# The experts' first layer with weights stationary and a turned result

### Which function is being tuned?

```python
def _L0_ffn_ref(x, Wg, bg, W1, b1, W2, b2):
    gate_scores = jax.nn.softmax(jnp.einsum('btd,de->bte', x, Wg) + bg, axis=-1)
    top1_idx = jnp.argmax(gate_scores, axis=-1)
    top1_mask = jax.nn.one_hot(top1_idx, NUM_EXPERTS, dtype=x.dtype)
    top1_weight = jnp.sum(gate_scores * top1_mask, axis=-1, keepdims=True)
    h = jax.nn.silu(jnp.einsum('btd,edh->bteh', x, W1) + b1)
    o = jnp.einsum('bteh,ehd->bted', h, W2) + b2
    return jnp.sum(o * top1_mask[..., None], axis=2) * top1_weight
...
x = _layernorm(x + _L0_attn_ref(x, L0_attn_W_qkv, L0_attn_W_out), axis=-1)
x = _layernorm(x + _L0_xattn_ref(x, ctx_1024, ...), axis=-1)
x = _layernorm(x + _L0_ffn_ref(x, L0_ffn_Wg, ...), axis=-1)
```

### What was edited?

The first layer swaps its operands: blocks of 128 columns of the expert's first matrix are the stationary operand and the 128 turned rows move, so the result lies with the hidden index on partitions, as the second layer needs it. The turns of the result, their two PSUM banks and the copies out of them go. ScalarE copies the expert's first matrix (2 x 1024 values per partition) to `w1now`, one of two places, two tiles ahead. The bias lies one value per partition and block instead of as a row that is spread over all partitions. Bias and Silu are done in two halves, and the row turn is moved behind the whole first layer.

```diff
 
         @block.scalar
         def _(act):
-            act.dma_start(b1[:, :, :], d["b1"].partition_broadcast(P)).then_inc(b_in, 16)
+            act.dma_start(b1[:, :, :], d["b1"]).then_inc(b_in, 16)
             act.wait_ge(less_ready, 1)
             act.activation(p[:, :, :], p[:, :, :], ACT.Exp).then_inc(exp_ready, 1)
             act.wait_ge(b_in, 16)
@@ -1380,30 +1380,29 @@
 
         xs = place(4, ROW)
         xsT = place(2, KT, P)
-        hid = place(2, FF)
-        hT = place(FF // P, P)
+
+        hid = place(2, FF // P, P)
         y = place(DM)
         r = place(DM)
         fo = place(2, DM)
         ident = place(P)
         b2 = place(E, DM)
+        w1now = sb("w1now", [P, 2, KT, FF])
...
 
-            def up(t, q, e, c, fresh=False):
-
-                if c == 0:
-                    pe.wait_ge(w_in, 32 * e + 32)
-                    pe.wait_ge(xt_ready, t + 1)
-                    if not fresh:
-                        pe.wait_ge(pre_ready, t - 1)
-                for i in range(KT):
-                    mm = pe.matmul(HP[q % 2][:, c * 512:(c + 1) * 512], xsT[:, q % 2, i, :],
-                                   w1[:, e, i, c * 512:(c + 1) * 512], start=(i == 0), stop=(i == KT - 1))
-                if c == 1:
-                    mm.then_inc(hp_ready, 1)
+            def up(t, q, fresh=False):
+
+                pe.wait_ge(w1_now, t + 1)
+                pe.wait_ge(xt_ready, t + 1)
+                if not fresh:
+                    pe.wait_ge(pre_ready, 2 * t - 2)
+                for j in range(FF // P):
+                    for i in range(KT):
+                        mm = pe.matmul(HP[q % 2][:, j * P:(j + 1) * P], w1now[:, q % 2, i, j * P:(j + 1) * P],
+                                       xsT[:, q % 2, i, :], start=(i == 0), stop=(i == KT - 1))
+                    if j % 4 == 3:
+                        mm.then_inc(hp_ready, 1)
 
             def expert(t):
                 return pe.value_load(tile_e[0:1, bass.ds(t, 1)], min_val=0, max_val=E - 1)
 
             turn_x(0, 0, 1, fresh=True)
             turn_x(1, 1, 1)
-            for c in range(2):
-                up(0, 0, expert(0), c, fresh=True)
+            up(0, 0, fresh=True)
 
             def tile(m, k):
 
 
                 t, q, first = 4 * m + k, k % 4, isinstance(m, int) and k == 0
                 if not is_last(m, k):
-                    e_next = expert(t + 1)
-                    up(t + 1, (q + 1) % 4, e_next, 0, fresh=first)
+                    up(t + 1, (q + 1) % 4, fresh=first)
                 e = expert(t)
-                pe.wait_ge(act_ready, t + 1)
-                for bank in range(2):
-                    if not first:
-                        pe.wait_ge(hs_ready[bank], t)
-                    for i in range(4):
-                        j = 4 * bank + i
-                        mm = pe.transpose(HT[bank][:, i * P:(i + 1) * P], hid[:, q % 2, j * P:(j + 1) * P], ident[:, :])
-                    mm.then_inc(ht_ready[bank], 1)
+                pe.wait_ge(w_in, 32 * e + 32)
                 if loads_ahead(m, k):
                     turn_x(t + 2, (q + 2) % 4, m + (k + 2) // 4 + 1)
-                if not is_last(m, k):
-                    up(t + 1, (q + 1) % 4, e_next, 1)
                 if not first:
                     pe.wait_ge(y_ready, t)
                 for j in range(FF // P):
                     if j % 4 == 0:
-                        pe.wait_ge(hs_ready[j // 4], t + 1)
-                    mm = pe.matmul(YP[:, 0:DM], hT[:, j, :], w2[:, e, j, :], start=(j == 0), stop=(j == FF // P - 1))
+                        pe.wait_ge(act_ready, 2 * t + 1 + j // 4)
+                    mm = pe.matmul(YP[:, 0:DM], hid[:, q % 2, j, :], w2[:, e, j, :], start=(j == 0), stop=(j == FF // P - 1))
                 mm.then_inc(yp_ready, 1)
 
             tiles(pe, tile)
@@ -1541,13 +1529,32 @@
             act.wait_ge(x_in[1], 16)
             act.dma_start(b2[:, :, :], d["b2"].partition_broadcast(P)).then_inc(b2_in, 16)
 
+            def silu(t, q):
+                for c in range(2):
+                    act.wait_ge(pre_ready, 2 * t + c + 1)
+                    at = hid[:, q % 2, 4 * c:4 * c + 4, :]
+                    act.activation(at, at, ACT.Silu).then_inc(act_ready, 1)
+
+            def first_weights(t, q, fresh=False):
+
+                e = act.value_load(tile_e[0:1, bass.ds(t, 1)], min_val=0, max_val=E - 1)
+                act.wait_ge(w_in, 32 * e + 32)
+                if not fresh:
+                    act.wait_ge(hp_ready, 2 * t - 2)
+                for i in range(KT):
+                    ins = act.activation(w1now[:, q % 2, i, :], w1[:, e, i, :], ACT.Copy)
+                ins.then_inc(w1_now, 1)
+
+            first_weights(0, 0, fresh=True)
+            first_weights(1, 1, fresh=True)
+            silu(0, 0)
+
             def tile(m, k):
                 t, q = 4 * m + k, k % 4
-                act.wait_ge(pre_ready, t + 1)
-                act.activation(hid[:, q % 2], hid[:, q % 2], ACT.Silu).then_inc(act_ready, 1)
-                act.wait_ge(ht_ready[0], t + 1)
-                act.activation(hT[:, 0:4, :], HT[0][:, :].rearrange("p (j i) -> p j i", i=P),
-                               ACT.Copy).then_inc(hs_ready[0], 1)
+                if loads_ahead(m, k):
+                    first_weights(t + 2, (q + 2) % 4)
+                if not is_last(m, k):
+                    silu(t + 1, (q + 1) % 4)
 
             tiles(act, tile)
 
@@ -1564,8 +1571,12 @@
 
             def biased(t, q):
                 e = expert(t)
-                dve.wait_ge(hp_ready, t + 1)
-                dve.tensor_tensor(hid[:, q % 2], HP[q % 2][:, :], b1[:, e, :], ALU.add).then_inc(pre_ready, 1)
+                for c in range(2):
+                    dve.wait_ge(hp_ready, 2 * t + c + 1)
+                    dve.tensor_tensor(hid[:, q % 2, 4 * c:4 * c + 4, :],
+                                      HP[q % 2][:, c * 512:(c + 1) * 512].rearrange("p (j i) -> p j i", i=P),
+                                      b1[:, e, 4 * c:4 * c + 4].unsqueeze(2).to_broadcast([P, 4, P]),
+                                      ALU.add).then_inc(pre_ready, 1)
 
             turned(0, 0)
             turned(1, 1)
@@ -1574,12 +1585,10 @@
             def tile(m, k):
                 t, q = 4 * m + k, k % 4
                 step.start(2 * t)
-                dve.wait_ge(ht_ready[1], t + 1)
-                dve.tensor_copy(hT[:, 4:8, :], HT[1][:, :].rearrange("p (j i) -> p j i", i=P)).then_inc(hs_ready[1], 1)
+                if not is_last(m, k):
+                    biased(t + 1, (q + 1) % 4)
                 if loads_ahead(m, k):
                     turned(t + 2, (q + 2) % 4)
-                if not is_last(m, k):
-                    biased(t + 1, (q + 1) % 4)
                 e = expert(t)
                 if isinstance(m, int) and k == 0:
                     dve.wait_ge(b2_in, 16)
@@ -1642,7 +1651,7 @@
             token_groups(nc, sem, d, OT, g_in, in_ready, x2r, logits)
         w1 = ctx.enter_context(nc.sbuf_tensor("w1", [P, E, KT, FF], F32))
         w2 = ctx.enter_context(nc.sbuf_tensor("w2", [P, E, FF // P, DM], F32))
-        b1 = ctx.enter_context(nc.sbuf_tensor("b1", [P, E, FF], F32))
+        b1 = ctx.enter_context(nc.sbuf_tensor("b1", [P, E, FF // P], F32))
         w_in = sem("e_w_in")
         route(nc, sem, d, x2r, logits, tile_e, XS, w1, w2, b1, w_in)
         experts(nc, sem, d, x2r, XS, tile_e, w1, w2, b1, w_in, out)
@@ -1662,7 +1671,7 @@
         "xattn_b_q": i["L0_xattn_b_q"].reshape(KT, P).T, "xattn_b_k": i["L0_xattn_b_k"].reshape(KT, P).T,
         "xattn_b_v": i["L0_xattn_b_v"], "xattn_b_out": i["L0_xattn_b_out"],
         "ffn_Wg": i["L0_ffn_Wg"], "ffn_bg": i["L0_ffn_bg"], "ffn_W1": i["L0_ffn_W1"],
-        "ffn_b1": i["L0_ffn_b1"], "ffn_W2": i["L0_ffn_W2"], "ffn_b2": i["L0_ffn_b2"],
+        "ffn_b1": i["L0_ffn_b1"].reshape(E, FF // P, P).transpose(2, 0, 1), "ffn_W2": i["L0_ffn_W2"], "ffn_b2": i["L0_ffn_b2"],
     }
```

More of the change, by code:

```diff
@@ L1395, in experts @@
         HP = [ctx.enter_context(nc.psum_tensor(f"HP{i}", [P, FF], F32)) for i in range(2)]
-        HT = [ctx.enter_context(nc.psum_tensor(f"HT{i}", [P, 512], F32)) for i in range(2)]
         XP = ctx.enter_context(nc.psum_tensor("XP", [P, 512], F32))
@@ L1402, in experts @@
         xp_ready, xt_ready = sem("e_xp"), sem("e_xt")
+        w1_now = sem("e_w1_now")
         hp_ready, pre_ready = sem("e_hp"), sem("e_pre")
         act_ready = sem("e_act")
-        ht_ready = [sem("e_ht0"), sem("e_ht1")]
-        hs_ready = [sem("e_hs0"), sem("e_hs1")]
         yp_ready, y_ready = sem("e_yp"), sem("e_y")
```

### What did one profiled run look like?

How to read it: one execution, slowest core, us unless ns; L and a number is a source line. 1 busy time by engine, 2 the same in 40 slices (tenths; PEclk the granted TensorE clock), 3 DMA queues, 4 the chain that set the end, 5 groups by cost and what they waited for, 6 DMA issues and landing times. The chain is left out here.

```text
span 1917.4 us, 58909 instructions
## 1 busy us (share of the span) xinstructions
PE 1697.4 (89%) x24330; PEld 1246.1 (65%) x24331; DVE 1156.5 (60%) x2279; ACT 771.6 (40%) x1679; POOL 498.4 (26%) x652
## 2 busy tenths in 40 slices
PE   6999999999999999999999499998998508999996
PEld 4777666776667666776677367776776305776774
DVE  4767666766667666767676256666666403455553
ACT  3555454555545454555555113333333201222221
POOL 1111131211131111312120124443443261333332
PEclk8999999999999999999999699999999759999999
DMA  8434344342434333443434211111110366001110
GB/s 245 111 85 112 80 109 106 92 103 77 110 97 116 77 99 94 117 99 90 104 82 96 79 55 56 56 56 56 56 56 1 131 232 215 30 29 33 33 33 13
DMA packets 110256, 168.70 MB, mean 88 GB/s; under 512 B 15016, under 2 KB 75767, under 8 KB 109784
## 3 DMA queue, kind: packets, MB, share of 16 engines
q1 hardware_dynamic: 104472, 146.37, 28.2%
q0 software_dynamic: 5280, 13.80, 2.2%
q10 hardware_dynamic: 288, 5.24, 0.6%
HBM read 67.68 MB, written 31.49 MB: 52 GB/s over the span
## 5 line engine op out<-in xcount | busy, mean ns | idle before, releaser
L523 DVE TENSOR_REDUCE nmax<-S 128x1 f32<-128x640 f32 (+7 forms) x512 | 361.5, 749 | 334.9 <-PE S L342 334.5
L464 ACT ACTIVATE prob<-S,nmax 128x640 f32<-128x640 f32 (+7 forms) x512 | 375.2, 738 | 301.5 <-DVE nmax L523 288.5
L337 PE MATMUL S<-ks,qs 64*128 64x512 f32 (+3 forms) x1536 | 319.7, 525 | 29.7 <-ACT prob L464 27.2
L374 PE MATMUL O<-x2r,vrep 32*64 32x96 f32 (+3 forms) x8192 | 319.6, 293 | 17.1 <-issue 16.2
L374 PE MATMUL O<-turned,vrep 32*64 32x256 f32 (+3 forms) x8192 | 320.7, 294 | 9.3 <-issue 9.3
L374 PEld LDWEIGHTS O<-x2r,vrep 32*64 32x64 f32 x8192 | 268.1, 131 | 42.5 <-issue 20.9
L374 PEld LDWEIGHTS O<-turned,vrep 32*64 32x64 f32 x8192 | 268.0, 131 | 11.6 <-issue 11.2
L337 PEld LDWEIGHTS S<-ks,qs 64*128 64x128 f32 x1536 | 134.1, 189 | 146.4 <-issue 110.7
L264 POOL TENSOR_TENSOR ob<-ob,xin 128x1024 f32<-128x1024 f32 x32 | 77.7, 2428 | 575.5 <-ACT ob L478 575.5
L318 PE MATMUL O<-ot,wh 128*128 128x512 f32 x512 | 162.7, 399 | 0.8 <-issue 0.8
L538 DVE STREAM_TRANSPOSE x2r<-prob 128x512 f32<-128x512 f32 (+3 forms) x256 | 150.9, 589 | 2.8 <-PE O L374 2.6
(11 more groups left out here) (158 smaller groups left out, 2291.1 us busy)
## 6 DMA issues: line engine op xcount, KB each, us to landing
vrep<-v SPq DMA_DIRECT2D x512, 128.0 KB, 2.4
ot<-attention_t SPq DMA_DIRECT2D x8, 2048.0 KB, 8.3
w<-in_ffn_W SPq DMA_DIRECT2D x16, 1024.0 KB, 9.5
wraw<-in_attn_W_qkv SPq DMA_DIRECT2D x64, 192.0 KB, 3.6
attention_t<-ob SPq DMA_DIRECT2D x16, 512.0 KB, 2.7
attention_t<-ob SPq DMA_DIRECT2D x128, 64.0 KB, 1.7
sorted_rows<-zero SPq DMA_DIRECT2D x1, 5148.0 KB, 19.0
x2r<-sorted_rows POOLq DMA_DIRECT2D x39, 132.0 KB, 2.4
```

The source lines that it names most:

```text
L337: pe.matmul(S[h][:, at], qs[rows, t * P:(t + 1) * P], ks[rows, part, keys], start=True, stop=True)
L374: mm = pe.matmul(O[h * D:(h + 1) * D, a, cols], vrep[rows, par, q, k, h * D:(h + 1) * D], x[h][rows, at, k % 4, q, :], start=(k == 0 and q ...
L464: act.activation(prob[:, h, PROB_AT[t]:PROB_AT[t] + (t + 1) * P], S[h][:, base:base + (t + 1) * P], ACT.Exp, bias=nmax[:, t, h:h + 1], acc ...
L523: dve.tensor_reduce(nmax[:, t, h:h + 1], S[h][:, base:base + (t + 1) * P], AX.X, ALU.max, negate=True).then_inc(max_ready, 1)
```

### How fast was the old version?

| what | value |
|---|---|
| median of 3 runs | 1915.57 us (1913.32 to 1918.8) |
| the profiled execution's own time | 1919.14 us |
| its span | 1917.4 us |
| mean granted TensorE clock | 0.957 |
| 1700 to 1800 us (experts): TensorE busy | 99.82 us |
| the same: VectorE, ScalarE, GpSimd busy | 51.70, 20.44, 31.95 us |
| the same: granted clock, DMA share | 1.00, 0.10 |
| 1560 to 1620 us (end of routing, first tiles): TensorE busy, granted clock | 34.81 us, 0.76 |

### What did the forecast say?

TensorE was taken to bound the experts' stage. 0.87 us of turns less 0.24 for the recut first layer saves 23 us over 37 tiles; with the last tile's 2 to 3, about 26 us less: 1889 us, between 1880 and 1898.

### What happened to the run time?

New time over old: 0.9862, so faster.

| | before | after |
|---|---|---|
| median, us | 1917.18 (1913.32 to 1924.88, 4 runs) | 1893.68 (1890.31 to 1898.45, 4 runs) |
| ratio after / before | | 0.9862 [0.9835, 0.989] |
| profiled execution, span, us | 1917.4 | 1892.7 |
| first row turn of the experts, us from the start | 1580.32 | 1582.62 |
| from there to the end (the experts' stage), us | 337.1 | 310.1 |

The kernel became faster by 23.5 us in the medians. The stages ahead of the experts do not end at the same moment in each execution: the first row turn came between 1575.42 and 1582.62 us in the eight profiled executions of this study. So what an edit did is read from the experts' stage.

A forecast was written before the change was run, and what follows sets the result against it.

The forecast's parts named there:

- the sum of 26 us: Whole kernel: the steady tiles' 23 us plus 2 to 3 us at the last tile, giving 1889 us.
- TensorE is the bound, and the turns cost 0.87 us per tile: Experts' stage, steady tile of 7.98 us without gaps on TensorE: removing the turns of the first layer's result saves 0.87 us.
- The first layer in 32 passes of 128 columns: Experts' first layer, eight passes of 512 columns recut: 3.68 us against 3.44 now, so 0.24 us more per tile.
- 23 us: Experts' stage, the 37 tiles after the first: each 0.63 us less, a tile of 7.35 us.
- The copies of the first matrix lie off the path: ScalarE, per tile: two copies of about 1.06 us each, some 3.4 us of 7.35 with its activations, delaying nothing.
- Before the first tile the copies and the missing turns cancel: Start of the experts' stage: copies add about 2 us; the first tile's turns and their waits give as much back.
- the last tile gives 2 to 3 us: End of the experts' stage: no wait for turned halves and no turns, an estimated 2 to 3 us saved.
- What releases those steps is ready before TensorE comes to it.: Experts' steady tile: inputs for both layers, the result's turns and the row turn are ready before TensorE needs them.

### Why was the prediction right, and what it left out?

The main cause of the gain is that TensorE, which has no gap in a steady tile, no longer turns the hidden values, and that the turn of the next rows was moved to where the rows have landed by then. A tile fell from 7.98 to 7.24 us, 27.4 us over 37 tiles, and the experts' stage became 27.0 us shorter. With eight turns per tile put back on TensorE, into PSUM banks that nobody reads, a tile took 8.12 us and the kernel 1919.2 us, as long as before. With the turns kept away but the row turn between the halves of the first layer, as before the change, it took 1910.8 us: three quarters of the gain were gone. The move alone, with the turns kept, was not run; it can be worth little, for the kernel before waited for rows only four times in that stage, 3.8 us in all.

- The time. Predicted were 1889 us, between 1880 and 1898; measured were 1893.68, a ratio of 0.9862 [0.9835, 0.989]. Right, and in part by luck: the sum of 26 us counted some 4 us too little for the tiles and had no term for 2.9 us of longer waits, two errors of opposite sign; the stage became 27.0 us shorter.
- TensorE is the bound, and the turns cost 0.87 us per tile. Right: putting them back made the tile 0.88 us longer.
- The first layer in 32 passes of 128 columns takes 0.24 us more per tile. The mechanism was right, the size too large: it took 3.57 us against 3.44, so 0.13 more. It was sized by the values' projection in self-attention, recorded at 3.84 us for 32 passes. Its passes start every 0.112 us too, as those of the new first layer do; but its second pass started 0.21 us after its first, so about 0.10 us of that row are a start that the new first layer does not pay. Why is not shown. A weight load, recorded at 0.19 us, did not set the pace: a pass started every 0.112 us. The Trainium skill, "TensorE: Matmul & The Clock Gate", section "Step-by-step: what each phase is for", says that TensorE pulls weight loads ahead of matmuls in flight; that pace agrees. Instead of 23 us the 37 tiles gave 27.4.
- The copies of the first matrix lie off the path. Right: cut from 1024 to 8 columns, they changed neither the first layer's 3.57 us nor the time, 1893.4 us.
- Before the first tile the copies and the missing turns cancel, and the last tile gives 2 to 3 us. The size was right and its place was not: the start gave 1.3 us and the end 1.2, together 2.5.
- "What releases those steps is ready before TensorE comes to it." Here a step is missing. It held in the steady tiles of the kernel before, but by less than a microsecond (a row load issued at 1753.82 us was turned at 1756.90, 3.08 us later, against 2.4 for landing): rows were turned 1.72 + 0.87 us into a tile of 7.98, and those 0.87 us were the turns that were to go. When the turns alone were taken from the kernel before, TensorE waited about 1.3 us for rows in every second tile, and the kernel took 1911.6 us. With the row turn then moved behind the first layer, a steady tile was 7.11 us without a wait, and the kernel took 1880.5. The change made that move too, and the prediction gave it no term: with the new first layer and the row turn in its old place the kernel took 1910.8 us, outside the range. It came out right because the change had what the prediction forgot.
- The sum has no term for longer waits in the first tiles. While the last four experts' weights are loaded, a row load took 4.7 us instead of 2.4, and the shorter tiles lost 7.8 us to waits and one slow second layer, nearly all of it there, where the kernel before lost 4.9. With all weights loaded during routing the waits went, the experts' stage was 7.8 us shorter, and the kernel took 1884.2 us.

### What carries over to other kernels?

Before you take work away from an engine that has no gaps, look at what arrives just in time for its next steps: the work that goes may be the time that a transfer needed. Read the distance from the issue of the load to its use, and compare it with the landing time. Here a load landed in 2.4 us; with 2.92 us from its issue to its use the kernel took 1893.7 us, and with the use half a layer earlier, where 1.3 us would have been left (2.42 less the wait of 1.09), it took 1910.8. Where the margin is thin, move the consumer later in the order; here that cost the engine nothing, for the tile of 7.11 us had no gap.

### What did the runs show of the hardware that was not expected?

- The same float32 multiplication cut into 32 passes of 128 columns, each with a weight load of its own, took 3.57 us against 3.43 for 8 passes of 512: fresh weights for every pass cost only 4% here.
- A wait of TensorE can cost more than its length. After waits of 2.98 us (changed kernel), 2.56 (turns put back) and 2.58 (no turns, row turn behind the first layer), the second layer that followed took 5.38, 5.36 and 5.30 us instead of 3.62, and the granted clock in them was 0.68, 0.68 and 0.67, a mean of stretches at 1.2 and at 2.4 GHz. After a wait of 3.14 us in the last of these kernels it took 6.23 us, at a granted clock of 0.58 and a DMA share of only 0.15; so heavy traffic beside it is not what makes it slow. After a wait of 2.60 us in the changed kernel it took only 3.69, at 1.00. What decides between them was not tried.
